# The scaled h split into float16 halves before it is turned, turned by DMA transposes, and y turned earlier on TensorE

**Trace summary.** One profiled execution on the slowest core, in us unless ns is written; L12 is line 12 of the kernel. 1 busy time (PEld: TensorE's weight loads), 2 busy tenths in 40 slices (PEclk: granted clock), 3 DMA queues, 4 the chain that ended last, 5 costly groups with the idle time before them and its releaser, 6 DMA issues.

```text
span 444.7 us, 4929 instructions
## 1 busy us (share of the span) xinstructions
PE 364.5 (82%) x1491; PEld 210.7 (47%) x1508; DVE 311.2 (70%) x552; ACT 226.3 (51%) x415; POOL 171.3 (39%) x173
## 2 busy tenths in 40 slices
PE   1977372586898989897998898997989899999984
PEld 1532150262554456564454556554454566556553
DVE  3579999727779676548696873849797746768542
ACT  1686683154352466656252748554334857443442
POOL 1067566205206152242507061605243334375542
PEclk9996887959999999999999999999999999999999
DMA  7422713310222313141414133231414032433400
GB/s 210 173 87 53 231 52 119 122 62 1 90 89 74 117 41 123 39 138 42 142 46 131 59 93 97 75 116 43 128 61 129 32 122 98 128 123 130 127 35 24
DMA packets 22394, 42.25 MB, mean 95 GB/s; under 512 B 4192, under 2 KB 8928, under 8 KB 22240
## 3 DMA queue, kind: packets, MB, share of 16 engines
q1 hardware_dynamic: 22368, 41.94, 29.3%
HBM read 34.59 MB, written 7.34 MB: 94 GB/s over the span
## 4 chain that ended last, share of the span: by engine, by line
PE 39%; DVE 30%; issue 9%; ACT 8%; DMA 6%; SPq 5%; POOL 1%; POOLq 0%; DVEq 0%; ACTq 0%
PE bank L465 10%; PE bank L396 7%; SPq L349 5%; PE bank L445 5%; DVE ca L1003 5%; DMA vt<-scr 4%; PE bank L430 3%; DVE bank L1048 3%; DVE vt L1043 3%; PE bank L383 2%; PE bank L390 2%; PE bank L492 2%; DVE vt L1147 2%; DMA scr<-home 2%; DVE hh L1067 2%
## 5 line engine op out<-in xcount | busy, mean ns | idle before, releaser
L465 PE MATMUL bank<-vt 128*128 128x512 f32 x160 | 81.9, 610 | 16.4 <-DVE bank L1048 8.3
L1003 DVE SCALAR_TENSOR_TENSOR ca<-bank,convw,ca 128x511 f32<-128x511 f32 (+2 forms) x72 | 53.8, 748 | 22.9 <-ACT ca L661 20.9
L661 ACT ACTIVATE tf<-bank 128x512 f32<-128x512 f32 x32 | 19.1, 598 | 79.1 <-PE bank L445 79.1
L1048 DVE TENSOR_TENSOR bank<-bank,expo 128x512 f32<-128x512 f32 x60 | 41.6, 694 | 23.3 <-PE bank L465 23.3
L864 POOL TENSOR_TENSOR vt<-vt,expo 128x512 f32<-128x512 f32 x48 | 51.4, 1093 | 8.2 <-DMA vt<-scr 8.2
L396 PE MATMUL bank<-xnT,wi 128*128 128x512 f32 x96 | 48.0, 624 | 5.3 <-DVE ca L1003 4.8
L881 POOL TENSOR_TENSOR xall<-xall,fout 128x256 f32<-128x256 f32 x16 | 16.5, 1033 | 92.0 <-DVE fout L1078 92.0
L445 PE MATMUL bank<-wq,xhi 128*128 128x512 bf16 x113 | 36.2, 392 | 17.5 <-DVE wq L1155 8.6
L853 POOL TENSOR_TENSOR hr<-hv,mhalf 128x1 f32<-128x1 f32 x16 | 8.6, 540 | 107.8 <-ACT hv L661 107.8
L465 PEld LDWEIGHTS bank<-vt 128*128 128x128 f32 x160 | 27.7, 189 | 39.6 <-issue 24.3
L445 PE MATMUL bank<-wq,xlo 128*128 128x512 bf16 x128 | 39.7, 393 | 0.0
(11 more groups left out here) (101 smaller groups left out, 712.3 us busy)
## 6 DMA issues: line engine op xcount, KB each, us to landing
scr<-home SPq DMA_DIRECT2D x16, 320.0 KB, 2.2
vt<-scr SPq DMA_DIRECT2D x16, 250.0 KB
vt<-scr SPq DMA_DIRECT2D x16, 220.0 KB
vt<-scr SPq DMA_DIRECT2D x32, 100.0 KB
vt<-scr SPq DMA_DIRECT2D x16, 200.0 KB
hh<-in_wf SPq DMA_DIRECT2D x6, 512.0 KB, 3.9
vt<-scr SPq DMA_DIRECT2D x16, 187.5 KB
vt<-scr SPq DMA_DIRECT2D x32, 75.0 KB
```

What stands on the lines that cost most here:

```text
L465: last = mm(SCAN[i % 2][:], vt[:, i % 2, k, DIN:VCOLS], vt[:, i % 2, k, 0:DIN], start=i == 0 and k == 0, stop=k != 3, skip_group_check=True)
L661: nc.scalar.activation(out_ap, in_ap, func, **kw).then_inc(s[name], 1)
L1003: stt(ca[:, c % 2, sh:SEQ], src[:, 0:SEQ - sh], convw[:, c, tap:tap + 1], ca[:, c % 2, sh:SEQ], ALU.mult, ALU.add).then_inc(s[name], 1)
L1048: v.tensor_tensor(acc, acc, decay((b % 2) * TPB + i, E_SCALE + k), ALU.mult).then_inc(s["scaled"], 1)
```

**Starting point.**

- median of 3 runs: 447.13 us (446.01 to 448.2)
- profiled execution, its time: 446.47 us
- its span: 444.7 us
- mean granted TensorE clock, share of full speed: 0.961
- TensorE matmul (PE) busy: 364.5 us, 82%
- VectorE (DVE) busy: 311.2 us, 70%
- ScalarE (ACT) busy: 226.3 us, 51%
- GpSimd (POOL) busy: 171.3 us, 39%
- DMA moved: 42.25 MB, mean 95 GB/s
- the chain that ended last: PE 39%, DVE 30%, issue 9%, ACT 8%, DMA 6%, SyncE's queue 5%

**Computes.**

```python
# feed-forward branch, D = 256, H = 1024, w_hat ternary in groups of 64 (held exactly in bfloat16)
gate, up = split(xn @ w_gate_up_hat.T)       # 2 x [tokens, 1024]
h = silu(gate) * up
hn = h * rsqrt(mean(h * h) + eps)
down = hn @ w_proj_hat.T                     # contracts over 1024, so hn has to be turned
# recurrent branch, DIN = 512
y = scan(...) + D * x
hg = y * silu(gate_of_y)
m = (hg * rsqrt(mean(hg * hg) + eps) * norm_w) @ out_proj_w.T   # hg has to be turned
```

**Patch.** The second half of `hh` now holds two float16 halves of the scaled h in its own layout (tokens on partitions): ScalarE writes `hhi` with the scale that before made `hn`, and VectorE writes `hlo` = h x scale - `hhi` in one instruction of 128x1024, put near the end of tile t ahead of `pre`. SyncE then issues two DMA transposes of 128x1024 float16, behind `spread_rows(t + 1)`, and `ffn_down` waits for both. The eight TensorE transposes of h, the two ScalarE copies and the two VectorE subtractions of 128x512 are gone. On TensorE `turn_y(t - 1)`, the four transposes of `hg`, now stands where `turn_h(t - 1)` stood, between `carry` and `stage(b, i, 0)`; before, it came after `side(b, i, 0)`. On ScalarE `norm_y` and `turn_y` of t-1 move up to where `split_h` stood. The normalization's `Square` writes its unused output over the halves and so waits for the transposes of the tile before.

```diff
@@ -239,7 +239,9 @@
         tf = sb("tf", [P, 2, 512])
         gjunk = sb("gjunk", [P, P])
         hh = sb("hh", [P, 2, HID])
-        h, hn = hh[:, 0, :], hh[:, 1, :]
+        h = hh[:, 0, :]
+        hsplit = hh[:, 1, :].bitcast(F16)
+        hhi, hlo = hsplit[:, 0:HID], hsplit[:, HID:2 * HID]
         hss = sb("hss", [P, 1])
         hv = sb("hv", [P, 1])
         hr = sb("hr", [P, 1])
@@ -350,6 +352,14 @@
                             .then_inc(s[f"v{k}_in"], 16)
                         r += n
 
+            def turn_h(t):
+                sp.wait_ge(s["hlo_sb"], t + 1)
+                if t > 0:
+                    sp.wait_ge(s["ffn_ps"], t)
+                for half, turned in ((hhi, hhiT), (hlo, hloT)):
+                    sp.dma_start_transpose(turned[:].rearrange("p (c t) -> p c t", t=P), half)\
+                        .then_inc(s["hT_in"], 16)
+
             def store(t):
                 sp.wait_ge(s["out_ready"], t + 1)
                 sp.dma_start(out[bass.ds(t * P, P), :], at_tile(xall, t)).then_inc(s["out_stored"], 16)
@@ -358,6 +368,7 @@
             for t in range(TILES):
                 if t < TILES - 1:
                     spread_rows(t + 1, (t + 1) % TPB)
+                turn_h(t)
                 if t > 0:
                     store(t - 1)
             store(TILES - 1)
@@ -475,24 +486,13 @@
                 mm(SCAN[(i + 1) % 2][:], bnat[:, i, :], sst[:], start=True, stop=True).then_inc(s["item_ps"], 1)
 
 
-            def turn_h(t):
-                pe.wait_ge(s["h_norm"], t + 1)
-                for g in range(2):
-                    for j in range(4):
-                        c = 4 * g + j
-                        last = nc.tensor.transpose(TB[g][:, P * j:P * (j + 1)], hn[:, P * c:P * (c + 1)], ident)
-                    last.then_inc(s["hT_ps"], 1)
-
             def ffn_down(t):
-                n = 0
-                for g in range(2):
-                    pe.wait_ge(s["hlo_sb"], 2 * t + g + 1)
-                    for c in range(4 * g, 4 * g + 4):
-                        for half in (hhiT, hloT):
-                            last = mm(OB[:, 0:DM], half[:, P * c:P * (c + 1)],
-                                      wq[:, KT * 2 * HALVES + c // 2, DM * (c % 2):DM * (c % 2 + 1)],
-                                      start=n == 0, stop=n == 2 * HT - 1)
-                            n += 1
+                pe.wait_ge(s["hT_in"], 32 * t + 32)
+                for n in range(2 * HT):
+                    c = n // 2
+                    last = mm(OB[:, 0:DM], (hhiT, hloT)[n % 2][:, P * c:P * (c + 1)],
+                              wq[:, KT * 2 * HALVES + c // 2, DM * (c % 2):DM * (c % 2 + 1)],
+                              start=n == 0, stop=n == 2 * HT - 1)
                 last.then_inc(s["ffn_ps"], 1)
 
 
@@ -568,7 +568,7 @@
                             pe.wait_ge(s["seg_exp"], (b + 1) * ROUNDS + len(DECAYS[0]))
                         if i == 0 and more or i == 1 and b == 0:
                             pe.wait_ge(s["xlo_sb"], (b + 2) * KT)
-                        turn_h(t - 1)
+                        turn_y(t - 1)
                     if i == TPB - 1 and more:
                         pe.wait_ge(s["conv_out"], (b + 2) * NCH)
                         prepare(b + 1, 0)
@@ -581,8 +581,6 @@
                         ffn_down(t - 1)
                     stage(b, i, 2)
                     side(b, i, 0)
-                    if t > 0:
-                        turn_y(t - 1)
                     if i < TPB - 1:
                         fold(b, i)
                     side(b, i, 1)
@@ -647,7 +645,6 @@
             pe.wait_ge(s["wo_scaled"], DIN // P)
             for b in range(BATCH):
                 sequence(b)
-            turn_h(TILES - 1)
             pe.wait_ge(s["ffn_out"], TILES - 1)
             ffn_down(TILES - 1)
             turn_y(TILES - 1)
@@ -716,7 +713,9 @@
             def norm_h(b, i):
                 t = b * TPB + i
                 act.wait_ge(s["ffn_h"], t * 2 + 2)
-                run(hn, h, ACT.Square, "h_sumsq", accum_out=hss[:])
+                if t > 0:
+                    act.wait_ge(s["hT_in"], 32 * t)
+                run(hh[:, 1, :], h, ACT.Square, "h_sumsq", accum_out=hss[:])
                 act.wait_ge(s["h_sumsq"], t + 1)
                 k = XS2 / HS2
                 run(hv[:], hss[:], ACT.Copy, "h_var", scale=k * k / HID / XS2 ** 2, bias=EPS32 * k * k)
@@ -724,12 +723,7 @@
             def scale_h(b, i):
                 t = b * TPB + i
                 act.wait_ge(s["h_rstd"], t + 1)
-                run(hn, h, ACT.Copy, "h_norm", scale=hr[:])
-
-            def split_h(t):
-                for g in range(2):
-                    act.wait_ge(s["hT_ps"], t * 2 + g + 1)
-                    run(hhiT[:, 512 * g:512 * (g + 1)], TB[g][:], ACT.Copy, "hhi_sb")
+                run(hhi, h, ACT.Copy, "hhi_sb", scale=hr[:])
 
             def norm_y(t):
                 act.wait_ge(s["hg_sb"], t + 1)
@@ -779,16 +773,14 @@
                         act.wait_ge(s["item_ps"], b * N_ITEMS + item(i, "off"))
                         conv_silu(b + 1, CC)
                     if t > 0:
-                        split_h(t - 1)
+                        norm_y(t - 1)
+                        turn_y(t - 1)
                     if i == TPB - 1 and more:
                         home_g(t + 1, 0)
                     half(b, i, 1)
                     if t > 0:
-                        norm_y(t - 1)
                         ffn_out(t - 1, i - 1, t > 2)
                     side(b, i, 0)
-                    if t > 0:
-                        turn_y(t - 1)
                     side(b, i, 1)
                     norm_h(b, i)
                     side(b, i, 2)
@@ -838,7 +830,6 @@
                 run(wo[:, c, :], wo[:, c, :], ACT.Copy, "wo_scaled", scale=normw[:, c:c + 1])
             for b in range(BATCH):
                 sequence(b)
-            split_h(TILES - 1)
             ffn_out(TILES - 1, TILES - 1, True)
             norm_y(TILES - 1)
             turn_y(TILES - 1)
@@ -1066,10 +1057,9 @@
                 dve.wait_ge(s["ffn_silu"], t * 2 + q + 1)
                 v.tensor_tensor(h[:, 512 * q:512 * (q + 1)], tf[:, q, :], UB[:], ALU.mult).then_inc(s["ffn_h"], 1)
 
-            def split_h(t, g):
-                dve.wait_ge(s["hhi_sb"], t * 2 + g + 1)
-                v.tensor_tensor(hloT[:, 512 * g:512 * (g + 1)], TB[g][:], hhiT[:, 512 * g:512 * (g + 1)],
-                                ALU.subtract).then_inc(s["hlo_sb"], 1)
+            def split_h(t):
+                dve.wait_ge(s["hhi_sb"], t + 1)
+                stt(hlo, h, hr[:], hhi, ALU.mult, ALU.subtract).then_inc(s["hlo_sb"], 1)
 
             def mamba_out(t, i):
                 dve.wait_ge(s["hg_rstd"], t + 1)
@@ -1098,16 +1088,12 @@
                     norm = b + 2 if i == TPB - 1 and b + 2 < BATCH else 1 if t == 0 else 0
                     if ahead:
                         home_x(nb, ni, b * N_ST + min(i + 1, N_ST))
-                    if t > 0:
-                        dve.wait_ge(s["h_norm"], t)
-                    half(b, i, 0)
                     if i > 0:
                         scale(b, i, 0)
                     if t > 0:
-                        split_h(t - 1, 0)
+                        dve.wait_ge(s["hlo_sb"], t)
+                    half(b, i, 0)
                     scale(b, i, 1)
-                    if t > 0:
-                        split_h(t - 1, 1)
                     if ahead:
                         skip(nb, ni)
                     half(b, i, 1)
@@ -1126,6 +1112,7 @@
                     add_y(b, i)
                     side(b, i, 2)
                     side(b, i, 3)
+                    split_h(t)
                     if ahead:
                         pre(nb, ni)
                         mask(t + 1, ni, range(2))
@@ -1193,8 +1180,6 @@
             dve.wait_ge(s["q_done"], NQ)
             for b in range(BATCH):
                 sequence(b)
-            split_h(TILES - 1, 0)
-            split_h(TILES - 1, 1)
             mamba_out(TILES - 1, TILES - 1)
 
 
```

More of the change, by code:

```diff
@@ L268, in build @@
             item_ps scaled y_sum state_decay state_new
-            gu_ps ffn_silu ffn_h h_sumsq h_var h_rstd h_norm
-            hT_ps hhi_sb hlo_sb ffn_ps ffn_out
+            gu_ps ffn_silu ffn_h h_sumsq h_var h_rstd
+            hhi_sb hlo_sb hT_in ffn_ps ffn_out
             hg_sb hg_sumsq hg_var hg_rstd hgT_ps hgT_sb mamba_ps mamba_out
```

**Estimate beforehand.** The kernel was taken as bound by TensorE and VectorE meeting in order at each tile's head, and in the last four tiles by SyncE's loop through DRAM. Sum: 447 + 18 + 10 + 2 = 477 us, range 456 to 520.

**Effect.** New time over old: 1.0832, so slower.

| | before | after |
|---|---|---|
| median | 447.59 us (446.01 to 448.2, 4 runs) | 484.73 us (483.19 to 485.66, 4 runs) |
| ratio | | 1.0832, 95% interval 1.0787 to 1.0877 |
| span of the profiled execution | 444.7 us | 481.4 us |
| mean granted TensorE clock | 0.961 | 0.901 |

A forecast was written before the change was run, and what follows sets the result against it.

The forecast's parts named there:

- TensorE waits for hg: Before each tile's first scan product, TensorE stands about 1.9 us for hg; 1.6 us net for eleven tiles, 18 us.
- the split's push: The split's 1.4 us at the tile's end pushes GpSimd back, so the first scan product starts 2.1 us later or more.
- The split ahead of the next tile's first products: At the tile's end, VectorE's split, about 1.4 us, comes ahead of the next tile's first mask and GpSimd's queue.
- The DMA transposes in the last sequence: In the last four tiles, SyncE's loop: 512 KB behind the loads, 3.4 us each, four make 14 us; 10 taken.
- The tail: At the kernel's end, TensorE's turn of h is traded for the DMA's: 2 us more.
- The danger of a slow transpose: In SyncE's loop, 10 us for a pair would make it the limit of every tile, beyond 520 us.
- The way to the other side: In eleven tiles hg arrives early, transposes hide behind loads, TensorE's 1.04 and VectorE's 0.6 us count: about 436 us; faster 0.09.

**Why the prediction was right in the whole and off in its parts.**

The forecast was 477 us with 456 to 520 as its range; the kernel took 484.7 us instead of 447.6, so it was slower, as forecast. SyncE writes a block called `home` to DRAM once for each tile, and the parts below are counted between these writes in one profiled execution of each kernel.

**The main cause.** The loss of 37.1 us has two parts, both shown by taking them away. With y's transposes, and ScalarE's work on them, put back where they stood (below: with y back), the kernel takes 467.4 us: their early place costs 17.4 us, the largest single item, because GpSimd finishes hg late and TensorE stands idle until it does (43.1 us of idle time ahead of those transposes in the whole execution). The remaining 20 us are the new way of h: VectorE's split of 1.27 us, which the head of the next tile waits for, and two DMA transposes that nothing hides at the end. With y back and the split left out as well the kernel takes 453.8 us, with y back and the DMA transposes left out 457.3.

**TensorE waits for hg: right.** The forecast was that y's transposes would stand where hg isn't ready, since GpSimd reaches it late, and that this costs 18 us in eleven tiles together with the split's push. That GpSimd's order is the reason was shown by computing hg ahead of the addition that delays it: 463.1 us, with the transposes still early. In the tile that the forecast read, its figures hold too: a wait of 1.9 us plus the push of the split was forecast and TensorE sat idle for 3.11, and the first scan product, forecast 2.1 us late, came 2.2 late (4.63 us behind the start of the carried-state product, 2.43 before). What the whole tile loses is more than the 1.6 us of the forecast: between SyncE's writes for tiles 2 and 12 the kernel lost 24.0 us in ten tiles, 16.7 by y's place and 7.3 by h's way.

**The missing term: the clock.** The forecast counted the wait once. TensorE's granted clock fell from 1.00 to 0.65 in the 4.9 us behind the idle stretch, two gate products took 1.06 us instead of 0.59, and the second scan product started 4.27 us behind the first instead of 2.66. With 20 transposes of the identity put into the hole, their output unread, and the wait for hg as it was, the kernel took 476.6 us instead of 484.7. That is 8 us of clock. The forecast said rightly that the h transposes filled a hole, and left out that a longer hole can cost the clock. In the kernel before, with the h transposes still in the hole, a wait for hg alone cost 8 us (455.0) and not 17; there the mean granted clock was 0.947 and not 0.901, and hg was also complete 1.2 us earlier behind the carried-state product, as the split wasn't ahead of it: with y back, hg was complete 4.10 us behind the start of that product with the split and 3.04 without.

**The split ahead of the next tile's first products: right, counted too small.** The forecast had it delaying the first mask and GpSimd's queue, inside the 1.6 us per tile. With y's place undone and all but 16 columns of the split left out, ten tiles took 12.6 us less, its whole 1.27 us each. What the change gives back by having no h transposes on TensorE, no copies of them and no two subtractions is some 4 to 5 us in ten tiles, an estimate by subtraction that no run tests.

**The DMA transposes in the last sequence: wrong, 10 us forecast.** The step said that the two transposes come behind the loads and lengthen SyncE's loop. Between the writes for tiles 12 and 15 the loop grew by 3.3 us, and with y back, leaving the transposes out took off only 1.7 us in these tiles. In the kernel with y back the last two rounds took 17.6 and 17.2 us (16.9 and 17.4 before the change), because SyncE waits there anyway until the loads have landed and issues the transposes in that time. Nor does SyncE's loop set the pace of these tiles in the changed kernel: its last write stands 13.6 us ahead of the last tile's carried-state product (9.0 before), and the chain passes through hg. Counted on TensorE, from the carried-state product of tile 11 to that of tile 15, the changed kernel lost 8.3 us, of which 3.6 went when y's transposes were put back. The forecast counted the wait for hg in eleven tiles only.

**The tail: wrong in size, 2 us forecast, 3.9 measured from the last tile's carried-state product on (8.5 from the last write, 4.6 of which is that the write comes earlier).** Where nothing follows, nothing hides the split, the two issues in a row (1.24 and about 1.3 us) and the landing (3.24 us): 6.57 us from the last y to the down product, where TensorE's turn needed 3.56. The down product then ran 3.58 us instead of 1.92, at a granted clock of 0.50, and 0.7 us came back elsewhere. In the kernel with y back the transposes cost more at the end: those of the tile before the last are issued behind 15 loads and land at 439.63 us, TensorE sits 2.27 us for them, and they stand ahead of the next scan product; leaving all of them out took the part behind the last write from 43.8 to 34.3 us.

**The sum.** The last sequence and the tail together were forecast at 12 us and measured at 11.8 (12.2 on TensorE's count). That is luck: part of it is the wait for hg, which the forecast had not put there. The 7.7 us between forecast and result lie in the tiles ahead of it: 24.9 us lost up to the write for tile 12, 18 forecast. The clock's 8 us are of that size.

**The danger of a slow transpose: not there.** The forecast priced one pair at 3.4 us from a plain write's rate; issue to landing of each took 3.1 to 3.3 us in the median (5.2 at most), and the last pair 4.5 us in all (465.72 to 470.24).

**The way to the other side.** The 436 us of the forecast follow from TensorE's freed 1.04 us in eleven tiles alone; with the 0.6 us of VectorE that it names the sum is 429. The 0.6 us have no source either: two subtractions of 0.68 us went, and a split forecast at 1.4 us came.

**What to carry to other kernels.**

Moving work to an earlier slot of an engine is worth what its input allows: look up when the last engine in the chain finishes that input, and through what that engine's own queue goes first. Work that lies in a hole of TensorE need not cost anything, and a hole that grows can cost the clock of the products behind it; price the hole with that work gone. A transfer in place of compute must be priced in the tail by its full chain (split, issue, landing, restart of the waiting engine), and in a loop that waits for transfers anyway it may cost almost nothing (1.7 us in three tiles here, and 9.5 at the end).

**What the runs showed of the hardware that I had not expected.**

Useless work sped TensorE up: 20 transposes of the identity, 2.35 us per tile, took 8 us off the kernel and raised the mean granted clock from 0.901 to 0.949 in the profiled executions. It isn't a rule: with y's transposes back, 8 such transposes moved the median from 467.4 to 465.4 us, with overlapping intervals. TensorE's first scaled scan product waited for VectorE there (2.01 us in one tile before the filling).

A VectorE instruction and GpSimd products slowed each other. With y's transposes back and the split moved into the next tile, the split of 128x1024 took 2.30 us beside GpSimd's products, and 1.27 us where GpSimd was idle; GpSimd's three products took 4.12 us instead of 3.14, and the kernel 482.7 us instead of 467.4. The Trainium skill, GPSIMD Engine Reference, section 1, Specifications, says that GpSimd shares its SBUF interfaces with VectorE, with contention for VectorE instructions that have two SBUF inputs; the split has two such inputs, and these rows agree.

Two DMA transposes of 128x1024 float16 per tile raised the DMA traffic by 8.4 MB over 16 tiles (50.33 against 41.94 MB) and the packets from 22,368 to 56,160, and yet each landed 3.1 to 3.3 us after its issue in the median.
